# The opening of a decoder layer: layer norm in three pieces, projections by batch and block, and the stacks of group 1 loaded before the attention starts

## The chip, the core and the metric

The kernel runs on one core of a Trainium2 chip. Its engines work from instruction streams of their own and meet only at semaphores: TensorE (PE in the rows, PEld for its weight loads), VectorE (DVE), ScalarE (ACT), GpSimd (POOL), and SyncE (SP), which here issues nearly all transfers. The metric is the device time of one execution in microseconds (us); lower is better.

## The reference

One pre-norm decoder layer on x of shape (2, 1024, 256), in three steps. Only the first one matters for this change.

```python
x = x + attn(layernorm(x))       # 16 heads of 16; a relative bias is added after the softmax; then a norm
x = x + xattn(layernorm(x), ctx) # 77 context rows, masked
x = x + ffn(layernorm(x))        # 8 experts, the best two for each row

# inside attn
q = split_heads(x @ Wq); k = split_heads(x @ Wk); v = split_heads(x @ Wv)
attn = softmax(einsum('bhqd,bhkd->bhqk', q, k) * e ** -0.5)
attn = attn + bias[None]
out = einsum('bhqk,bhkd->bhqd', attn, v)
```

## The kernel before, in words

**The opening stage.** Both batches of x (1,024 rows each, that is 8 tiles of 128 rows) are loaded, each with two transfers. VectorE computes the layer norm of batch 0 and then of batch 1 (`normalise`: statistics of 8 tiles, a square root on ScalarE, a reciprocal, 8 scalings). TensorE turns the normalised tiles in pairs (`turn_pair`, eight pairs), through the two last banks of PSUM. A copy takes every turned pair out: ScalarE for batch 0, VectorE for batch 1 (L1001). ScalarE then writes a second copy of the turned rows in their natural order (`natural`, four copies per batch), which the key and value projections read.

**The projections.** The list `proj` (L325) holds 16 pieces of 512 columns for queries and keys and 8 pieces for values. TensorE works through it over six banks. Each of the 16 query and key pieces, q = 0 to 15, is split into three bf16 parts, by a chain over two engines:

- `first_part(q)`, ScalarE, L784: bank to part 0, rounded to bf16. From q = 4 on it waits until the parts of q - 4 have been written to memory, because `parts` has four buffers.
- `first_rest(q)`, VectorE, L1006: bank minus part 0. `largest(q)`, L1016: the largest size, for a bound.
- `second_part(q)`, ScalarE, L788: the rest rounded to bf16.
- `third_part(q)`, VectorE, L1011: the rest minus part 1.
- SyncE then writes the three parts of q to memory (L433).

VectorE's order is `first_rest(q)`, `largest(q)`, `third_part(q - 1)`. ScalarE's is `first_part(q)`, `second_part(q - 1)`.

**From the projections to the attention.** The parts come back from memory in another layout, as the stacks `q_stk` and `k_stk` of one group of four heads (`load_block`, L423: two transfers per block, six blocks per group). Group 0's blocks are issued between the last writes of parts. After part 15, VectorE works out a bound over all heads; TensorE multiplies it out (`head_bounds`) ahead of the last two value pieces, and VectorE sets a flag. Each engine that has a general path (SyncE, TensorE, VectorE) loads the flag into a register and branches past the general path, which these inputs don't need. SyncE then loads three more rows of group 0's query stack from `shift_parts` (L470). The attention of group 0 waits until the semaphore `stk_in[0]` counts 13 arrivals: 12 blocks and these rows.

**The attention itself** is 64 stages of four heads: scores (L1774), exponentials on ScalarE (L813), values (L1751). Cross attention and the experts follow. Nothing in them is touched by the change.

The order of the work is written out by hand: each engine's instructions run in the order of the program, and a wait holds up everything behind it on its engine. Line numbers name lines of the program before the change, except in what is shown of the change itself.

Of the kernel before, what the change touches and what calls it, by code (L numbers as in the profile page):

```python
# [29 lines left out]
HG = 4  # L30
# [20 lines left out]
VARYING = (0, 0, 2, 4)  # L51
ROUNDS = ((0, 2), (2, 5), (5, 8), (8, 11), (11, 14), (14, 16))
# [16 lines left out]
def decoder_layer(nc, x, ctx_in, mask, wq, wk, wv, rel_rows, attn_g, attn_b, xwq, xwk, xwv, xwu, xbu,  # L69
# [9 lines left out]
    with scope:  # L79
# [193 lines left out]
        x_in = [sem(f"x_in{b}") for b in range(B)]  # L273
# [51 lines left out]
        proj = ([(kind, m, n) for m in range(KC) for kind in "qk" for n in range(4)]  # L325
# [51 lines left out]
        def _(sp):  # L377
            def load_x(b):
                rows = x[b].rearrange("(a c o) f -> o a c f", c=CP, o=2)
                for o in range(2):  # L380
                    sp.dma_start(x_sb[64 * (1 - o):64 * (2 - o), CP * b:CP * (b + 1), :], rows[o]).then_inc(x_in[b], 16)

            def load_weights(dst, src):
                sp.dma_start(dst[:, :, :], src.rearrange("(k p) n -> p k n", p=P)).then_inc(w_in, 16)
# [56 lines left out]
            sp.wait_ge(zero_out, 32)  # L441
            sp.wait_ge(ones_set, 2)
# [5 lines left out]
            with needed(nc.sync, sp, 0):  # L448
                sp.wait_ge(stk_in[0], 16 * (NSTK - 1))
# [12 lines left out]
                sp.wait_ge(shift_out, 16 * B)  # L462

                load_parts(0, 0, 0, stk_again, 0)
                sp.wait_ge(stk_again, 16 * (NSTK - 1))
# [37 lines left out]
            for g in range(NG):  # L503
# [156 lines left out]
        def _(pool):  # L660
# [18 lines left out]
            pool.wait_ge(ones_set, 2)  # L679
# [73 lines left out]
        def _(act):  # L753
# [8 lines left out]
            def natural(b):  # L762

                act.wait_ge(xt_ready[b], CP // 2)
                for k in range(KC):
                    for o in range(2):
                        src = xt_tile[:, k, S * b + 64 * (1 - o):S * b + 64 * (1 - o) + 1]
                        dst = xt_nat[:, k, S * b + o:S * b + o + 1]
                        nc.scalar.copy(dims(dst, [2, CP], [16, 64]), dims(src, [P, CP], [1, 64])).then_inc(nat_ready, 1)

            sqrt_of_var(0, CP)
            for pair in range(CP // 2):
                act.wait_ge(xt_ps, pair + 1)
                nc.scalar.copy(xt_tile[:, :, 2 * P * pair:2 * P * (pair + 1)],
                               ps[:, 6 + pair % 2, :].rearrange("p (k n) -> p k n", k=KC)).then_inc(xt_ready[0], 1)
            sqrt_of_var(CP, NT)
            for b in range(B):
                natural(b)
# [11 lines left out]
            for c, (kind, m, n) in enumerate(proj):  # L790
                if c == v_at[0]:
                    second_part(len(qk_at) - 1)
                if kind == "v":
                    act.wait_ge(proj_ps, c + 1)
                    nc.scalar.copy(v_sb[:, m, 2 * n:2 * n + 2, :],
                                   ps[:, c % PB, :].rearrange("p (t f) -> p t f", t=2)).then_inc(v_ready, 1)
                else:
                    q = qk_at.index(c)
                    first_part(q)
                    if q >= 1:  # L800
                        second_part(q - 1)
# [152 lines left out]
        def _(dve):  # L954
# [21 lines left out]
            def normalise(src, dst, b, eps):  # L976

                for t in range(CP * b, CP * (b + 1)):
                    last = nc.vector.bn_stats(stats[:, t, :], src[:, t, :])
                link(last)  # L980
                for t in range(CP * b, CP * (b + 1)):
                    last = nc.vector.bn_aggr(mv[:, t, :], stats[:, t, :])
                link(last)
                r = rstd[:, CP * b:CP * (b + 1)]
                nc.vector.tensor_scalar(r, mv[:, CP * b:CP * (b + 1), 1], eps, None, ALU.add).then_inc(ln_var, 1)
# [3 lines left out]
                for t in range(CP * b, CP * (b + 1)):  # L989
# [4 lines left out]
            for b in range(B):  # L994
# [346 lines left out]
            def root3(ch):  # L1341
# [3 lines left out]
                else:  # L1345
                    nc.vector.tensor_scalar(rstd[:, rows], mv[:, rows, 1], 1e-5, None, ALU.add).then_inc(ln_var, 1)
                    dve.wait_ge(ln_std, B + 1)
# [229 lines left out]
            for n, (first, end) in enumerate(ROUNDS):  # L1577
# [12 lines left out]
                dve.wait_ge(ln_std, B + n + 2)  # L1590
# [8 lines left out]
        def _(pe):  # L1599
            pe.wait_ge(w_in, 16 * 5)  # L1600
# [19 lines left out]
            def project(c):  # L1620
                kind, m, n = proj[c]
                if c >= PB:
# [3 lines left out]
                    else:  # L1626
                        pe.wait_ge(rest1, qk_at.index(c - PB) + 1)
                if c == 0:
                    pe.wait_ge(xt_ready[0], CP // 2)
                if c == 2:  # L1630
                    pe.wait_ge(xt_ready[1], CP // 2)
                if c == proj.index(("k", 0, 0)):
                    pe.wait_ge(nat_ready, 4 * B)
# [14 lines left out]
            for pair in range(CP // 2):  # L1648
# [546 lines left out]
```

## Time and profile before

| what | us |
|---|---|
| median of three runs | 840.39 |
| the three runs | 2676.09, 839.98, 840.39 |
| the profiled execution: its time | 842.16 |
| the profiled execution: its span, first to last instruction | 840.1 |
| TensorE busy in it | 745.0 (89%) |
| ScalarE, VectorE, GpSimd busy in it | 405.2, 367.7, 139.7 |
| first score matmul of the attention | 70.76 |

The first of the three runs lies far above the other two; the median is one of those two. A row of a timeline gives the start of a group of like instructions, its length, the engine, the line, what was written from what, and behind it in brackets how long the engine had stood idle and what ended that. A row with SPq is the issue of a transfer, not the transfer.

### The profile page before, as it was taken

How to read it: one execution, taken by the hardware profiler on the slowest of the kernel's cores; microseconds unless marked ns; L12 is line 12 of the kernel's file. 1: busy time of each engine (PE TensorE's matmuls, PEld its weight loads, DVE VectorE, ACT ScalarE, POOL GpSimd, SP SyncE). 2: the span in 40 equal slices, each digit the busy share in tenths (PEclk: the TensorE clock that was granted, in tenths of full speed). 3: DMA queues.
4: the chain of work that ended last, by engine and by line, in shares of the span. 5: the costliest groups of instructions: out<-in, count | busy, mean ns of one | idle time of the engine just before them, and what ended most of it. 6: DMA issues, size and time to landing. Idle time of an engine off the chain costs nothing.

```text
span 840.1 us, 17813 instructions
## 1 busy us (share of the span) xinstructions
PE 745.0 (89%) x6653; PEld 437.8 (52%) x6654; DVE 367.7 (44%) x1032; ACT 405.2 (48%) x509; POOL 139.7 (17%) x125
## 2 busy tenths in 40 slices
PE   2997999999999999989877896999999999999820
PEld 1463544554444444445544563667677676676620
DVE  5691221110355255486474450444444444444337
ACT  2556989887889899657254231112112121121113
POOL 5001051010000000200033231233211212212410
PEclk9997999999999999989688798999999999999975
DMA  9677757950202303073247844444444444444443
GB/s 212 155 246 233 233 178 233 293 167 2 78 26 73 96 3 96 12 255 131 76 146 270 288 183 162 116 124 108 119 120 100 126 118 105 125 112 114 77 119 100
DMA packets 81428, 116.16 MB, mean 138 GB/s; under 512 B 11165, under 2 KB 69751, under 8 KB 79029
## 3 DMA queue, kind: packets, MB, share of 16 engines
q1 hardware_dynamic: 74204, 105.79, 40.7%
q0 software_dynamic: 7152, 9.38, 6.7%
q8 instruction: 50, 0.82, 0.4%
q14 instruction: 22, 0.17, 0.1%
HBM read 72.81 MB, written 42.33 MB: 137 GB/s over the span
## 4 chain that ended last, share of the span: by engine, by line
PE 78%; DVE 8%; DMA 4%; issue 3%; ACT 3%; SPq 2%; POOL 2%; POOLq 0%; DVEq 0%; ACTq 0%
PE ps L1774 15%; PE ps L2085 14%; PE ps L2102 14%; PE ps L1751 13%; PE ps L1644 4%; PE ps L2093 3%; PE ps L1910 2%; DMA head_rows<-const_head_rows 1%; PE ps L1789 1%; PE ps L1733 1%; PE ps L1827 1%; PE ps L1949 1%; PE ps L2075 1%; DMA sums_by_row<-arena 1%; PE ps L1979 1%
## 5 line engine op out<-in xcount | busy, mean ns | idle before, releaser
L813 ACT ACTIVATE arena<-ps 128x1024 f32<-128x1024 f32 x256 | 241.0, 1034 | 36.9 <-PE ps L1774 36.3
L1774 PE MATMUL ps<-arena 99*32 99x512 bf16 x2048 | 162.7, 389 | 5.5 <-issue 2.9
L1751 PE MATMUL ps<-arena 128*32 128x256 f32 x2048 | 159.2, 381 | 0.7 <-issue 0.7
L2085 PE MATMUL ps<-arena 128*128 x280 | 129.2, 605 | 0.5 <-ACT arena L924 0.5
L2102 PE MATMUL ps<-arena,xh_tag 128*128 x560 | 126.8, 379 | 1.6 <-DVE xh_tag L1499 1.6
L2102 PEld LDWEIGHTS ps<-arena,xh_tag 128*128 128x128 f32 x560 | 103.7, 190 | 15.0 <-issue 2.3
L924 ACT COPY arena<-ps 128x256 f32<-128x256 f32 x35 | 13.0, 372 | 203.1 <-PE ps L2075 203.1
L731 POOL DMA_INDIRECT sums_by_row<-arena x39 | 60.3, 1547 | 228.6 <-DVE arena L1521 227.3
L1751 PEld LDWEIGHTS ps<-arena 128*32 128x32 f32 x2048 | 65.3, 111 | 52.8 <-issue 2.7
L1494 DVE TENSOR_TENSOR xh_tag<-ps,xh_tag 128x1024 f32<-128x1024 f32 x35 | 42.9, 1225 | 91.9 <-PE ps L2085 91.9
L2085 PEld LDWEIGHTS ps<-arena 128*128 128x128 f32 x280 | 51.8, 195 | 53.0 <-issue 53.0
L1774 PEld LDWEIGHTS ps<-arena 99*32 99x32 bf16 x2048 | 39.0, 95 | 73.4 <-ACT arena L813 50.3
L928 ACT ACTIVATE xh_tag<-xh_tag 128x1024 f32<-128x1024 f32 x35 | 37.0, 1057 | 35.4 <-DVE xh_tag L1494 35.4
L722 POOL DMA_INDIRECT rows_by_expert<-xh_tag,slot x32 | 31.4, 980 | 134.1 <-DVE slot L1395 125.6
L892 ACT ACTIVATE arena<-ps 78x1024 f32<-78x1024 f32 x32 | 32.3, 1020 | 36.8 <-PE ps L1864 36.6
L1519 DVE TENSOR_TENSOR arena<-ps,arena 128x256 f32<-128x256 f32 x35 | 14.9, 424 | 74.2 <-PE ps L2102 69.8
L1499 DVE COPY xh_tag<-ps 128x1024 f32<-128x1024 f32 x35 | 42.7, 1221 | 6.5 <-PE ps L2093 5.8
L2093 PE MATMUL ps<-ident,xh_tag 128*128 128x128 f32 x280 | 37.3, 277 | 4.7 <-PEq L350 2.5
L2093 PEld LDWEIGHTS ps<-ident,xh_tag 128*128 128x128 f32 x280 | 33.3, 143 | 8.7 <-issue 2.9
L1863 PE MATMUL ps<-arena 96*78 96x512 bf16 x64 | 26.6, 415 | 9.5 <-DMA arena<-q_parts 7.7
L692 POOL COPY arena<-arena 128x512 f32<-128x512 f32 x8 | 5.0, 624 | 168.9 <-PE ps L1751 111.9
L1644 PE MATMUL ps<-arena 128*128 128x512 f32 x64 | 30.5, 635 | 1.5 <-DVE arena L1001 0.8
(239 smaller groups left out, 792.4 us busy)
## 6 DMA issues: line engine op xcount, KB each, us to landing
xh_tag<-in_L_ffn_b SPq DMA_DIRECT2D x35, 512.0 KB, 3.7
rows_by_expert<-arena SPq DMA_DIRECT2D x9, 1950.0 KB, 14.6
arena<-in_L_ffn_W SPq DMA_DIRECT2D x16, 1024.0 KB, 10.0
arena<-q_parts SPq DMA_DIRECT2D x96, 128.0 KB, 2.6
arena<-k_parts SPq DMA_DIRECT2D x48, 128.0 KB
q_parts<-arena SPq DMA_DIRECT2D x12, 384.0 KB, 2.6
arena<-rows_by_expert SPq DMA_DIRECT2D x35, 130.0 KB, 2.1
arena<-in_L_ffn_b SPq DMA_DIRECT2D x35, 128.0 KB, 3.0
```

What stands on the lines that cost most here:

```text
L731: nc.gpsimd.indirect_dma_start(out=sums_dram, out_offset=bass.IndirectOffsetOnAxis(ap=rows, axis=0), in_=y_sb[:, buf, :], in_offset=None, ...
L813: nc.scalar.activation(probs_of(stage, h), ps[:, 2 * (u % 2):2 * (u % 2) + 2, :].rearrange("p a n -> p (a n)"), ACT.Exp, scale=float(D) ** ...
L892: nc.scalar.activation(probs2[:, hg % 2, 2 * pr:2 * pr + 2, :], ps[0:CTX + 1, 2 * (u % 2):2 * (u % 2) + 2, :], ACT.Exp, scale=float(DH) ** ...
L928: nc.scalar.activation(hid, hid, ACT.Gelu).then_inc(h_act, 1)
L1494: nc.vector.tensor_tensor(hid, ps[:, 0:2, :].rearrange("p a n -> p (a n)"), b1_row[:, buf, :], ALU.add).then_inc(h_sum, 1)
L1499: nc.vector.tensor_copy(hid_t, ps[:, 4:6, :].rearrange("p a (k n) -> p (a k) n", n=P)).then_inc(ht_ready, 1)
L1644: last = nc.tensor.matmul(bank, w[:, k, P * m:P * (m + 1)], src[:, k, 512 * n:512 * (n + 1)], start=(k == 0), stop=(k == KC - 1))
L1751: last = nc.tensor.matmul(ps[32 * h:32 * h + 32, 4 + half, at:at + 256], v_grp[n % 2][:, kt, h, :], probs_of(stage, h)[:, 256 * part:256 * ...
L1774: last = nc.tensor.matmul(ps[c:c + 32, 2 * (u % 2) + half, :], k_stk[buf][:, h, P * st + c:P * st + c + 32], q_stk[buf][:, h, 512 * half:5 ...
L2085: last = nc.tensor.matmul(ps[:, half, :], xs_t[:, buf, k, :], w1_sb[:, bass.ds(e, 1), k, 512 * half:512 * (half + 1)].squeeze(1), start=(k ...
L2093: last = nc.tensor.transpose(ps[:, 4 + k // 4, P * (k % 4):P * (k % 4 + 1)], hid[:, P * k:P * (k + 1)], ident[:, :])
L2102: last = nc.tensor.matmul(ps[:, 6, 0:D], hid_t[:, k, :], w2_sb[:, bass.ds(e, 1), k, :].squeeze(1), start=(k == 0), stop=(k == HID // P - 1))
```

## The change

Seven edits, all in the opening and on the way from it to the attention:

1. x is loaded and normalised in three pieces: tiles 0 to 3, 4 to 7 and 8 to 15. The weights are counted on the semaphore of the piece that they are needed with, and the identity matrix is loaded first.
2. TensorE no longer waits at its start for all weights. It turns two pairs, projects two pieces, turns two pairs, projects two pieces, then two key pieces, then turns batch 1.
3. `proj` goes by batch, kind and block of 512 columns, both row halves m beside each other: the first eight pieces are all of batch 0.
4. ScalarE takes the turned pairs of batch 1 out as well; VectorE's four copies go. The natural-order copies of batch 1 are spread between the parts of the pieces.
5. ScalarE's order of parts is new: `first_part` of the pieces 0 to 3 ahead of everything, and `first_part(q + 3)` behind `second_part(q)`.
6. GpSimd zeroes the three extra rows of group 0's query stack at the start. The transfer of these rows from `shift_parts` goes; in its place SyncE adds 16 to `stk_in[0]`, at the place where the transfer stood.
7. Group 1's twelve stack transfers are issued right behind the last parts, ahead of SyncE's flag and of that addition.

```diff
+LN_TILES = ((0, CP // 2), (CP // 2, CP), (CP, NT))
...
-        proj = ([(kind, m, n) for m in range(KC) for kind in "qk" for n in range(4)]
+        proj = ([(kind, m, 2 * b + n) for b in range(B) for kind in "qk" for n in range(2) for m in range(KC)]
...
+            sp.dma_start(ident[:, :], consts["ident"]).then_inc(x_in[0], 16)
             load_x(0)
-            sp.dma_start(ident[:, :], consts["ident"]).then_inc(w_in, 16)
-            load_weights(wq_sb, wq)
+            load_weights(wq_sb, wq, x_in[1])
             load_x(1)
-            load_weights(wk_sb, wk)
-            load_weights(wv_sb, wv)
+            load_weights(wk_sb, wk, w_in)
+            load_x(2)
+            load_weights(wv_sb, wv, x_in[2])
...
                 if first <= q < first + 6:
                     load_block(0, 0, 0, stk_in[0], 0, q - first)
+            load_parts(0, 1, 0, stk_in[1], 1)
             sp.wait_ge(zero_out, 32)
-            sp.wait_ge(ones_set, 2)
+            sp.wait_ge(ones_set, 3)
...
+            sp.sem_inc(stk_in[0], 16)
...
-            def load_group(b, g, buf, parts_too=True):
-                if parts_too:
+            def load_group(b, g, buf):
+                if NG * b + g >= 2:
                     load_parts(g // 2, g % 2, b, stk_in[buf], buf)
...
-                load_group(0, g, g % 2, g >= 1)
                 if g == 0:
                     all_parts_out()
+                else:
+                    load_group(0, g, g % 2)
...
+            nc.gpsimd.memset(q_stk[0][96:99, :, :], 0.0).then_inc(ones_set, 1)
...
+            for half in range(2):
+                sqrt_of_var(*LN_TILES[half])
+                turned(2 * half)
+                turned(2 * half + 1)
+            for n in range(4):
+                natural(0, n)
+            sqrt_of_var(*LN_TILES[2])
...
+            for q in range(4):
+                first_part(q)
+            turned(4)
+            turned(5)
+            second_part(0)
+            turned(6)
+            turned(7)
+            for q in range(1, len(qk_at)):
+                second_part(q)
+                if q < 5:
+                    natural(1, q - 1)
+                if q + 3 < len(qk_at):
+                    first_part(q + 3)
...
-            for b in range(B):
-                dve.wait_ge(x_in[b], 32)
-                normalise(x_sb, xh, b, 1e-5)
+            for n, (first, end) in enumerate(LN_TILES):
+                dve.wait_ge(x_in[n], 48)
+                normalise(x_sb, xh, first, end, 1e-5)
...
-            for pair in range(CP // 2, NT // 2):
-                dve.wait_ge(xt_ps, pair + 1)
-                nc.vector.tensor_copy(xt_tile[:, :, 2 * P * pair:2 * P * (pair + 1)],
-                                      ps[:, 6 + pair % 2, :].rearrange("p (k n) -> p k n", k=KC)).then_inc(xt_ready[1], 1)
...
-            for pair in range(CP // 2):
-                turn_pair(pair)
-            for c in range(2):
+            pe.wait_ge(x_in[0], 48)
+            for half in range(2):
+                turn_pair(2 * half)
+                turn_pair(2 * half + 1)
+                project(2 * half)
+                project(2 * half + 1)
+            for c in range(4, PB):
                 project(c)
             for pair in range(CP // 2, NT // 2):
                 turn_pair(pair)
-            for c in range(2, len(proj)):
+            for c in range(PB, len(proj)):
```

The order of ScalarE around the first wait for a buffer of `parts`. L784 and L788 of before are `first_part` and `second_part`. Before, from pieces 0 and 1 to the second part of piece 4:

```order
L784 CAST arena<-ps 128x512 [waits proj_ps] x2
L788 CAST arena<-arena 128x512 [waits rest1]
L784 CAST arena<-ps 128x512 [waits proj_ps]
L788 CAST arena<-arena 128x512 [waits rest1]
L784 CAST arena<-ps 128x512 [waits proj_ps]
L788 CAST arena<-arena 128x512 [waits rest1]
L784 CAST arena<-ps 128x512 [waits parts_out0,proj_ps]
L788 CAST arena<-arena 128x512 [waits rest1]
L784 CAST arena<-ps 128x512 [waits parts_out1,proj_ps]
L788 CAST arena<-arena 128x512 [waits rest1]
```

The first wait for a written buffer (`parts_out0`, for piece 4) stands behind the second parts of pieces 0, 1 and 2. In the change, the same stretch of ScalarE, where L798 is `first_part`, L802 `second_part`, L783 takes a turned pair out and L779 is one natural-order copy:

```order
L798 CAST arena<-ps 128x512 [waits proj_ps] x4
L783 COPY arena<-ps 128x2x256 [waits xt_ps] x2
L802 CAST arena<-arena 128x512 [waits rest1]
L783 COPY arena<-ps 128x2x256 [waits xt_ps] x2
L802 CAST arena<-arena 128x512 [waits rest1]
L779 COPY arena<-arena 128x8x64 [waits xt_ready1]
L798 CAST arena<-ps 128x512 [waits parts_out0,proj_ps]
L802 CAST arena<-arena 128x512 [waits rest1]
L779 COPY arena<-arena 128x8x64 [waits xt_ready1]
L798 CAST arena<-ps 128x512 [waits parts_out1,proj_ps]
L802 CAST arena<-arena 128x512 [waits rest1]
```

The wait for `parts_out0` now stands behind the second parts of pieces 0 and 1 alone, and the second part of piece 2 stands behind that wait.

SyncE from the write of piece 14 to its flag, before (L433 writes parts, L423 loads a stack block, L360 loads the flag):

```order
L433 DMA k_parts<-arena 128x3x512 [waits part2]
L423 DMA arena<-k_parts 16x4096
L423 DMA arena<-q_parts 16x4096
L433 DMA k_parts<-arena 128x3x512 [waits part2]
L360 TENSOR_LOAD flags [waits flag_set,ones_set,zero_out]
```

In the change the write of piece 15 (the second L437) is followed by loads of a stack, of which there are twelve, group 1's:

```order
L437 DMA k_parts<-arena 128x3x512 [waits part2]
L427 DMA arena<-k_parts 16x4096
L427 DMA arena<-q_parts 16x4096
L437 DMA k_parts<-arena 128x3x512 [waits part2]
L427 DMA arena<-k_parts 16x4096
L427 DMA arena<-q_parts 16x4096
```

and only the last two of these twelve are followed by the flag:

```order
L427 DMA arena<-k_parts 16x4096
L427 DMA arena<-q_parts 16x4096
L361 TENSOR_LOAD flags [waits flag_set,ones_set,zero_out]
L362 COMPARE_AND_BRANCH
L457 UNCONDITIONAL_BRANCH [waits parts_out1,parts_out2,parts_out0,parts_out3,stk_in1,stk_in0]
```

The flag, and with it the addition to `stk_in[0]` that the first score waits for, has moved behind twelve issues.

## Rows read from the trace of the kernel before

**Rows 1.** The chain that ended last, 0 to 110 us: start, length, what.

```profile
15.99 3.83 PE ps L1616 x16
...
20.48 5.92 PE ps L1644 x8
...
29.73 24.56 PE ps L1644 x56
...
70.76 0.39 PE ps L1774 x2
71.16 2.93 issue
```

**Rows 2.** Timeline of VectorE: start, length, engine, line, operation, idle time before.

```profile
8.41 2.71 DVE L979 BATCH_NORM_STATS2 stats<-x_sb 128x6 f32<-128x256 f32 x8 [8.41 <-DMA x_sb<-in_x]
11.15 0.64 DVE L982 BATCH_NORM_AGGREGATE mv<-stats 128x2 f32<-128x6 f32 x8
11.83 0.67 DVE L985 TENSOR_SCALAR rstd<-mv 128x8 f32<-128x8 f32 x1
13.01 2.67 DVE L990 TENSOR_SCALAR xh_tag<-x_sb,mv,rstd 128x256 f32<-128x256 f32 x8
...
23.41 0.95 DVE L998 COPY arena<-arena 128x1537 f32<-128x1537 f32 x1
...
33.83 0.69 DVE L1006 TENSOR_TENSOR arena<-ps,arena 128x512 f32<-128x512 f32 x1 [4.16 <-ACT arena L784]
...
63.04 1.28 DVE L1011 TENSOR_TENSOR arena<-arena 128x512 bf16<-128x512 f32 x2
```

**Rows 3.** Timeline of ScalarE in the same stretch.

```profile
17.14 0.59 ACT L774 COPY arena<-ps 128x512 f32<-128x512 f32 x1 [4.40 <-PE ps L1616]
...
29.71 3.66 ACT L769 COPY arena<-arena 128x512 f32<-128x512 f32 x4 [5.52 <-DVE arena L1001]
...
39.58 0.59 ACT L784 CAST arena<-ps 128x512 bf16<-128x512 f32 x1 [1.42 <-DMA q_parts<-arena]
40.06 0.62 ACT L788 CAST arena<-arena 128x512 bf16<-128x512 f32 x1
...
68.71 0.59 ACT L795 COPY arena<-ps 128x512 f32<-128x512 f32 x1 [1.14 <-PE ps L1639]
```

**Rows 4.** Timeline of TensorE's weight loads: the pace of the first projections.

```profile
24.06 0.33 PEld L1644 LDWEIGHTS ps<-arena 128*128 128x128 f32 x1 [0.52 <-issue]
24.91 0.23 PEld L1644 LDWEIGHTS ps<-arena 128*128 128x128 f32 x1 [0.52 <-issue]
25.39 0.19 PEld L1644 LDWEIGHTS ps<-arena 128*128 128x128 f32 x1 [0.24 <-issue]
```

**Rows 5.** Timeline of SyncE's issues, and GpSimd's first work after the opening.

```profile
26.32 3.67 SPq L411 DMA_DIRECT2D arena<-in_L_attn_rel_table  x8
...
30.04 1.30 SPq L414 DMA_DIRECT2D shift_parts<-arena  x2
...
65.57 0.58 SPq L433 DMA_DIRECT2D k_parts<-arena  x1
...
67.61 0.33 SPq L470 DMA_DIRECT2D arena<-shift_parts  x1
...
69.44 0.62 POOL L692 COPY arena<-arena 128x512 f32<-128x512 f32 x1 [56.97 <-ACT arena L795]
69.47 0.54 SPq L423 DMA_DIRECT2D arena<-k_parts  x1
...
77.56 0.59 SPq L423 DMA_DIRECT2D arena<-q_parts  x1
```

**Rows 6.** Issue to landing, us: the four transfers of x; the writes of parts.

```profile
DMA to landing us min/median/max: 5.0/7.8/10.6
...
DMA to landing us min/median/max: 2.5/2.7/4.4
```

**Rows 7.** Windows of TensorE's idle stretch: us, busy by engine, granted clock, DMA share, GB/s.

```profile
73.00:74.00 1.00, 0.00 (x0) 0.00 (x0) 0.00 (x0) 0.00 (x0) 0.00 (x0) 0.50 0.27 90
```

More of the change, by code:

```diff
@@ L270, in decoder_layer @@
         ps = scope.enter_context(nc.psum_tensor("ps", [P, 8, 512], F32))
-        x_in = [sem(f"x_in{b}") for b in range(B)]
+        x_in = [sem(f"x_in{n}") for n in range(len(LN_TILES))]
         w_in, rel_in, table_fill, table_in = sem("w_in"), sem("rel_in"), sem("table_fill"), sem("table_in")
@@ L448, in _ @@
             with needed(nc.sync, sp, 0):
-                sp.wait_ge(stk_in[0], 16 * (NSTK - 1))
+                for buf in range(2):
+                    sp.wait_ge(stk_in[buf], 16 * (NSTK - 1))
                 all_parts_out()
@@ L462, in _ @@
                 sp.wait_ge(shift_out, 16 * B)
-                load_parts(0, 0, 0, stk_again, 0)
-                sp.wait_ge(stk_again, 16 * (NSTK - 1))
-            def load_group(b, g, buf, parts_too=True):
-                if parts_too:
+                sp.dma_start(q_stk[0][96:99, :, :], shift_dram[0, :, 0:HG, :]).then_inc(stk_again, 16)
+                for o in range(2):
+                    load_parts(0, o, 0, stk_again, o)
+                sp.wait_ge(stk_again, 16 * (2 * NSTK - 1))
+            sp.sem_inc(stk_in[0], 16)
+            def load_group(b, g, buf):
+                if NG * b + g >= 2:
                     load_parts(g // 2, g % 2, b, stk_in[buf], buf)
@@ L760, in sqrt_of_var, with natural, turned @@
                 nc.scalar.activation(r, r, ACT.Sqrt).then_inc(ln_std, 1)
-            def natural(b):
+            def natural(b, n):
                 act.wait_ge(xt_ready[b], CP // 2)
[L765 to L771, printed above, removed]
-            for pair in range(CP // 2):
+                k, o = divmod(n, 2)
+                src = xt_tile[:, k, S * b + 64 * (1 - o):S * b + 64 * (1 - o) + 1]
+                dst = xt_nat[:, k, S * b + o:S * b + o + 1]
+                nc.scalar.copy(dims(dst, [2, CP], [16, 64]), dims(src, [P, CP], [1, 64])).then_inc(nat_ready, 1)
+            def turned(pair):
                 act.wait_ge(xt_ps, pair + 1)
                 nc.scalar.copy(xt_tile[:, :, 2 * P * pair:2 * P * (pair + 1)],
-                               ps[:, 6 + pair % 2, :].rearrange("p (k n) -> p k n", k=KC)).then_inc(xt_ready[0], 1)
-            sqrt_of_var(CP, NT)
-            for b in range(B):
-                natural(b)
+                               ps[:, 6 + pair % 2, :].rearrange("p (k n) -> p k n", k=KC)).then_inc(xt_ready[2 * pair // CP], 1)
+            for half in range(2):
[5 more added lines that the diff above has]
+            sqrt_of_var(*LN_TILES[2])
             def first_part(q):
@@ L788, in second_part @@
                 nc.scalar.copy(parts[:, q % 4, 1, :], rest[:, q % 4, :]).then_inc(part1, 1)
[L790 to L801, printed above, removed]
+            for q in range(4):
[11 more added lines that the diff above has]
+                    first_part(q + 3)
+            for n, c in enumerate(v_at):
+                act.wait_ge(proj_ps, c + 1)
+                nc.scalar.copy(v_sb[:, n // 4, 2 * (n % 4):2 * (n % 4) + 2, :],
+                               ps[:, c % PB, :].rearrange("p (t f) -> p t f", t=2)).then_inc(v_ready, 1)
             act.sem_inc(s_free, 2)
@@ L974, in inverse_root, with normalise @@
                     link(nc.vector.scalar_tensor_tensor(out=r, in0=t, scalar=1.5, in1=r, op0=ALU.add, op1=ALU.mult))
-            def normalise(src, dst, b, eps):
-                for t in range(CP * b, CP * (b + 1)):
+            def normalise(src, dst, first, end, eps):
+                for t in range(first, end):
                     last = nc.vector.bn_stats(stats[:, t, :], src[:, t, :])
                 link(last)
-                for t in range(CP * b, CP * (b + 1)):
+                for t in range(first, end):
                     last = nc.vector.bn_aggr(mv[:, t, :], stats[:, t, :])
                 link(last)
-                r = rstd[:, CP * b:CP * (b + 1)]
-                nc.vector.tensor_scalar(r, mv[:, CP * b:CP * (b + 1), 1], eps, None, ALU.add).then_inc(ln_var, 1)
+                r = rstd[:, first:end]
+                nc.vector.tensor_scalar(r, mv[:, first:end, 1], eps, None, ALU.add).then_inc(ln_var, 1)
                 n_ln[0] += 1
@@ L988, in normalise @@
                 link(nc.vector.reciprocal(r, r))
-                for t in range(CP * b, CP * (b + 1)):
+                for t in range(first, end):
                     last = nc.vector.tensor_scalar(dst[:, t, :], src[:, t, :], mv[:, t, 0:1], rstd[:, t:t + 1],
@@ L1589, in _ @@
                 nc.vector.tensor_scalar(r, mv[:, first:end, 1], 4e-5, None, ALU.add).then_inc(ln_var, 1)
-                dve.wait_ge(ln_std, B + n + 2)
+                dve.wait_ge(ln_std, len(LN_TILES) + n + 2)
                 link(nc.vector.reciprocal(r, r))
@@ L1646, in project @@
                 last.then_inc(proj_ps, 1)
-            for pair in range(CP // 2):
-                turn_pair(pair)
-            for c in range(2):
+            pe.wait_ge(x_in[0], 48)
[5 more added lines that the diff above has]
+            for c in range(4, PB):
                 project(c)
```

28 lines of the change are left out of this document (16 added, 12 removed).

## The prediction

> **What bounds the kernel now.** I read the chain of waits first, up to the attention's start, and then each engine's timeline in that stretch. TensorE starts at 15.99, when the weights are there; the first projections begin at 20.48, the other 14 query and key pieces at 29.73, and the first score comes at 70.76 [rows 1]. In between TensorE is not the engine that sets the end. VectorE starts to split the projected pieces at 33.83 and ends with the last third part at 63.04 + 1.28 = 64.32 [rows 2]: 30.5 us for 16 pieces, 1.9 us each. What follows is a fixed tail: a bound, two value pieces, their copy at 68.71 [rows 3], the flag, and the first score 70.76 - 64.32 = 6.44 us behind VectorE's end. The score's eight matmuls then break off after two and go on at 71.16 + 2.93 = 74.09, with "issue" as the cause [rows 1]: no engine and no transfer releases them. So the attention runs from 74.09, which is 9.77 behind VectorE's end. The change lies wholly in front of this point, and what lies behind it waits only for what it produces. I therefore ask at what time the attention starts.
>
> **Part 1: the split starts earlier.** The first 0.5 MB of x landed 5.0 us after its issue, at 5.7 [rows 6]; now the identity is ahead of it and the piece is two transfers of 0.25 MB, so I take 6.2. The norm of 8 tiles takes 2.71 + 0.64 us and then 13.01 - 11.83 = 1.18 us up to the first scaling [rows 2]; of 4 tiles 1.36 + 0.32 + 1.18 = 2.9 us. Scalings are 2.67 / 8 = 0.33 us each [rows 2], so the first pair is there at 9.8. Two pairs at 3.83 / 4 = 0.96 us [rows 1] and a copy of 0.59 [rows 3] give the first projection at 12.5 instead of 20.48.
>
> It gains less than these 8 us, because the new order puts things behind each other. The weight loads of the first projections stand 0.85 us apart until 24.91, and then 0.48 and 0.44 (24.56 us for 56 matmuls) [rows 1, 4]: TensorE ran at half pace for 4.4 us of projections and 8.9 us from its first transpose. Now two pieces (8 matmuls) come ahead of the pairs 2 and 3. If the slow pace follows TensorE's own start it ends between 12.5 + 4.4 = 16.9 and 9.8 + 8.9 = 18.7, and the two pieces end at 18.1 to 19.0; I take 18.5. The Trainium skill, page "TensorE: Matmul & The Clock Gate", section "Part 1: The HAM clock gate", states that the throttled clock is the default and that activity releases it. By that rule the slow stretch moves with the first work, as taken here; with a slow pace up to 24.9 at a fixed time instead, the sum would be 1.8 us higher.
>
> Then two pairs at half of 0.96 (an estimate, full pace) and a copy: 20.1. Four natural-order copies, 3.66 us [rows 3]: 23.8. Only behind them ScalarE takes the square root of the third piece (VectorE waits there), 0.5 us: 24.3. Eight scalings, 2.67 us, and the table fill, 0.95 us [rows 2]: the first subtraction starts at 28.0, **5.8 us earlier** than 33.83. Ends: 26.8 if the slow pace is over by 15, 29.8 if it lasts to 24.9. The third piece of x is not late: all weights, its companion among them, were in by 15.99 [rows 1]. VectorE's four copies that move to ScalarE stood ahead of 33.83 and are in this difference. GpSimd's zeroing is hidden: it idles for 57 us until 69.44 [rows 5].
>
> **Part 2: the split gets slower.** Before, `second_part(q - 1)` stands behind `first_part(q)`, which waits for the write of piece q - 4. Between that write and the third part that it holds up lie three pieces. One turn is: the write, issue to landing 2.5 to 4.4 with a median of 2.7 [rows 6], taken as 2.65 where nothing else is being moved; `first_part` and `second_part`, 39.58 to 40.06 + 0.62 = 1.10 us [rows 3]; the third part, 0.7 us with its wait [rows 2]. That is 4.45 us for three pieces, 1.5 each, below VectorE's own 1.8 (three operations, whose spacing is 1.28 - 0.69 = 0.6 [rows 2]), so VectorE set the pace. Now `first_part(q + 3)` waits for the write of piece q - 1 and stands ahead of `second_part(q + 1)`. The same turn serves only two pieces: **2.2 us each**, above 1.8. VectorE waits in every turn.
>
> The first write is also late. SyncE fills the table behind VectorE's table fill (28.0) with eight issues, 3.67 us, and two more of 1.30 us [rows 5]; it is free at 33.0 and writes part 0 then, though that is done at 31. Third part of piece 2: 33.0 + 4.45 = 37.4. Five more turns to piece 12: 37.4 + 22.3 = 59.7, and 0.9 for the two turns in which group 0's blocks share the queue (3.1 instead of 2.65): 60.6. Piece 13 follows half a turn and that share later, at 63.2; 14 and 15 are no longer held by writes, 1.8 and 0.6 us: the split ends at 65.5, **1.2 us later** than 64.32, so that it takes 37.5 instead of 30.5 us. Ends: 62.5 (start at 26.8, landings at the lowest 2.5) and 70 (start at 29.8, six turns with landings of 3.5).
>
> **Part 3: group 1's stacks stand ahead of the flag.** Before, SyncE had issued the last parts at 65.57 + 0.58 = 66.15, 1.83 behind VectorE's end, and came to the next transfer at 67.61, 1.46 later, with the flag in between [rows 5]. Now twelve issues stand there. The same twelve took 69.47 to 78.15, 8.7 us; at the shortest, 0.54 each, 6.5 us [rows 5]. I take 8.2. SyncE adds to `stk_in[0]` at 65.5 + 1.8 + 8.2 + 1.5 = 77.0. TensorE itself comes to the first score at 65.5 + 6.4 = 71.9, and if the break of 3.3 us (70.76 to 74.09) runs while it waits, it is ready at 75.3. So the addition decides: **77.0, 11.5 us behind VectorE's end instead of 9.77**. The transfer of three rows that is saved gains nothing, since it was issued at 67.61 and a landing of some 2.5 us comes before 70.76. Group 1's stacks come some 8 us early for a group that starts 30 us later. TensorE's granted clock was 0.50 at 73 to 74, that is 1.2 GHz, after its idle stretch [rows 7]; the changed kernel idles there for as long or longer, so the slow start of the attention remains and costs nothing new.
>
> **The sum.** 5.8 earlier, 7.0 longer, 1.7 for SyncE: 77.0 - 74.1 = 2.9 us later. Against the profiled execution that is 842.2 + 2.9 = 845.1; it stood 1.8 above the median of 840.39, so for a median **843.3**.
>
> **Rivals.**
>
> - VectorE keeps setting the pace. That needs a turn under 2 x 1.8 = 3.6 us, so a landing under 1.8; the lowest row is 2.5 [rows 6], which speaks against it. Then the split ends at 28.0 + 30.5 = 58.5, the attention starts at 70.0, 4.1 earlier: 836.3.
> - The addition doesn't decide, as twelve issues on a queue with less traffic take 6.5 us: start at 75.3, 1.2 later: 841.6. The early stacks then do nothing at all, as nobody waited for them.
> - The landings are long. Writes and blocks share the queue, and the row reaches 4.4 [rows 6]. With 3.5 in all turns the split ends at 70, the start is at 81.5, 7.4 later: 847.8. This decides from a landing of 2.8 on.
> - The break of the first score isn't hidden. The row shows it inside eight matmuls, behind a branch, with nothing that releases it [rows 1]. If its 3.3 us begin only when the first matmul is let go, the attention runs from 80.3: 846.6. The Trainium skill, page "Runtime: NRT & Kernel Launch", section "Instruction fetch mechanics", says that a taken branch to a target outside the fetched pages forces a fetch before execution goes on. By that rule the fetch starts at the branch, and TensorE's wait for SyncE covers it; no run so far shows which.
>
> **How the numbers follow.** Forecast 0.50 (its own range 841.9 to 845.5), VectorE's pace 0.10, addition doesn't decide 0.12, long landings 0.16, break not hidden 0.12. The range holds eight in ten from 838.5 to 848.5: it leaves out most of the first rival and the end of the third. Two per cent, 16.8 us, is about what a measurement of this kernel can tell from no change. Faster by that would need a start of the attention at 57, before the split ends in any case here: 0.01. Slower by that needs landings of 4.4 in all six turns (10.5 us more) and the break on top: 0.03. Within: 0.96.
>
> **What would show it.** VectorE's first subtraction near 28 and its last third part near 65.5 confirm parts 1 and 2; a gap ahead of every second L1026, with ScalarE's L798 idle for a transfer of parts, is the turn of two. If VectorE is gapless, part 2 is wrong. TensorE's first score near 77, released by SyncE and not by ScalarE, shows part 3; a break inside its first eight matmuls would be the last rival. The forecast is wrong altogether if the stages behind the start change their length.

## The result, and the profile after

| what | before | after |
|---|---|---|
| median of 10 runs, us | 840.48 | 853.07 |
| ratio, with its 95% interval | | 1.0146 (1.0122 to 1.0171) |
| the profiled execution: its time, us | 842.16 | 851.16 |
| first subtraction of the split (VectorE) | 33.83 | 34.07 |
| last third part ends | 64.32 | 72.04 |
| the attention runs from | 74.09 | 84.53 |

The changed kernel is slower by 1.5%. The forecast was 843.3 with a range up to 848.5, so it missed. The attention starts 10.4 us later and the profiled execution is 9.0 us longer (between the medians it is 12.6 us): the loss lies ahead of the attention. Of the 7.5 us between the start that I gave (77.0) and the one measured, 6.1 are in the first subtraction, which I had put at 28.0.

The chain of waits of the changed kernel, up to the attention (start, length, what), answers to [rows 1]:

```profile
1.99 4.35 DMA x_sb<-in_x
6.37 1.42 DVE stats L998 x4
8.22 0.84 DVE rstd L1004
9.53 6.72 DVE xh_tag L1009 x2
16.39 1.95 PE ps L1630 x8
...
19.01 6.07 PE ps L1662 x8
...
26.66 3.67 ACT arena L779 x4
30.61 2.67 DVE xh_tag L1009 x8
...
42.21 0.58 ACT arena L798
...
78.85 1.75 SPq L427
...
83.25 0.67 SPq L361
84.53 1.07 PE ps L1796 x7
```

Everything up to 8.22 is as early as forecast. Then two scalings take 6.72 us, where eight took 2.67 before [rows 2]. TensorE's first transposes come at 16.39, no earlier than before (15.99) [rows 1]; the 6 us by which TensorE was to start earlier (9.8 in the prediction) are lost in this one row. VectorE's timeline, cut to single instructions where it is slow (the columns are those of [rows 2]):

```profile
8.22 0.83 DVE L1004 TENSOR_SCALAR rstd<-mv 128x4 f32<-128x4 f32 x1
9.32 0.18 DVE L1007 RECIPROCAL rstd<-rstd 128x4 f32<-128x4 f32 x1 [0.27 <-ACT rstd L771]
9.53 3.12 DVE L1009 TENSOR_SCALAR xh_tag<-x_sb,mv,rstd 128x256 f32<-128x256 f32 x1
...
12.57 3.68 DVE L1009 TENSOR_SCALAR xh_tag<-x_sb,mv,rstd 128x256 f32<-128x256 f32 x1
...
18.65 0.17 DVE L1004 TENSOR_SCALAR rstd<-mv 128x4 f32<-128x4 f32 x1
```

No wait is shown: the instructions themselves are long. L1004 takes 0.83 us on 4 columns, and 0.17 when it comes again at 18.65. GpSimd's timeline of the same stretch tells what stands beside them:

```profile
5.51 3.51 POOL L687 MEMSET arena<- 3x4096 bf16 x1
8.96 3.53 POOL L688 MEMSET arena<- 3x4096 bf16 x1
12.44 3.66 POOL L689 MEMSET arena<- 3x4096 bf16 x1
```

These are the three fills of three partitions; the first is the zeroing that the change adds. They end at 9.02, 12.49 and 16.10. L1004 ends at 9.05, the two long scalings at 12.65 and 16.25. Each long instruction of VectorE ends within 0.16 us behind a fill.

The trace of the kernel before has the same pattern once. Its second fill (the first runs from 5.51) is

```profile
8.96 3.51 POOL L678 MEMSET arena<- 3x4096 bf16 x1
```

It ends at 12.47, and the addition L985 of [rows 2], 0.67 us long on 8 columns, ends at 12.50. The same addition takes 0.17 us at 19.02, where no fill runs.

The split and its tail answer to [rows 2, 3, 5]. VectorE's first and last steps, and its first waits for ScalarE's second parts:

```profile
34.07 0.68 DVE L1021 TENSOR_TENSOR arena<-ps,arena 128x512 f32<-128x512 f32 x1
...
43.35 0.69 DVE L1026 TENSOR_TENSOR arena<-arena 128x512 bf16<-128x512 f32 x1 [3.23 <-ACT arena L802]
...
47.80 0.69 DVE L1026 TENSOR_TENSOR arena<-arena 128x512 bf16<-128x512 f32 x1 [0.67 <-ACT arena L802]
...
52.50 0.69 DVE L1026 TENSOR_TENSOR arena<-arena 128x512 bf16<-128x512 f32 x1 [0.91 <-ACT arena L802]
...
70.76 1.28 DVE L1026 TENSOR_TENSOR arena<-arena 128x512 bf16<-128x512 f32 x2
```

ScalarE's and TensorE's rows that go with them:

```profile
42.21 0.58 ACT L798 CAST arena<-ps 128x512 bf16<-128x512 f32 x1 [3.55 <-DMA q_parts<-arena]
...
84.53 1.90 PE L1796 MATMUL ps<-arena 99*32 99x512 bf16 x16 [8.13 <-SPq L474]
```

VectorE has ten such waits, 8.1 us together; before, it had none for a second part. From 52.50 on one stands ahead of every third part but the last two, and not ahead of every second one as I had written; two pieces together take 4.45 to 5.2 us all the same. The split takes 72.04 - 34.07 = 38.0 us (30.5 before, 37.5 forecast). The first score is released by SyncE's addition (L474), 84.53 - 72.04 = 12.5 us behind VectorE's end (9.77 before, 11.5 forecast), and its matmuls don't break off.

### The profile page after: what moved, and what is told of

It reads as the page before. It is cut to its first block, busy times and chain, and to the rows that moved or that the text cites. A ratio compares the mean times of both kernels' runs of the same rounds, so it can differ in the third digit from the quotient of the medians.

```text
span 849.3 us, 17825 instructions
## 1 busy us (share of the span) xinstructions
PE 744.8 (88%) x6653; PEld 432.8 (51%) x6654; DVE 372.7 (44%) x1030; ACT 406.4 (48%) x514; POOL 143.4 (17%) x126
## 4 chain that ended last, share of the span: by engine, by line
PE 74%; DVE 10%; DMA 5%; ACT 4%; SPq 3%; issue 2%; POOL 2%; POOLq 0%; ACTq 0%; DVEq 0%
PE ps L1796 15%; PE ps L2107 14%; PE ps L2124 14%; PE ps L1773 13%; PE ps L2115 3%; PE ps L1932 2%; DMA q_parts<-arena 2%; PE ps L1811 1%; SPq L427 1%; DVE xh_tag L1009 1%; PE ps L1755 1%; PE ps L1849 1%; PE ps L1971 1%; PE ps L2097 1%; DMA sums_by_row<-arena 1%
## 5 line engine op out<-in xcount | busy, mean ns | idle before, releaser
L1662 PE MATMUL ps<-arena 128*128 128x512 f32 x64 | 32.2, 647 | 4.6 <-DVE arena L1021 3.2
## 6 DMA issues: line engine op xcount, KB each, us to landing
arena<-in_L_ffn_W SPq DMA_DIRECT2D x16, 1024.0 KB, 10.4
```

The source lines that it names most:

```text
L1662: last = nc.tensor.matmul(bank, w[:, k, P * m:P * (m + 1)], src[:, k, 512 * n:512 * (n + 1)], start=(k == 0), stop=(k == KC - 1))
```

## The experiments

Theory: GpSimd's fills hold VectorE's scalings, and that is the whole miss of part 1; parts 2 and 3 stand as forecast. The rival for part 1 was that the order of transfers holds x or the weights back. Each ratio below is against runs of the kernel before on the same chip.

### The fills wait for the norm

```diff
             nc.gpsimd.memset(v2_sb, 0.0)
+            pool.wait_ge(xh_ready, NT)
             nc.gpsimd.memset(q_stk[0][96:99, :, :], 0.0).then_inc(ones_set, 1)
```

> The changed kernel, with GpSimd's three fills of three-row blocks (3.5 us each) held back until all 16 tiles are scaled. Theory: a fill that runs on GpSimd holds VectorE's scalings, so without it the first four take 1.4 us instead of 7.4, everything behind comes 6 us earlier, the attention starts at 78.5 instead of 84.5, and the time is 1.007 of the kernel before instead of 1.0146. Rival: the scalings are held by the transfers of the smaller pieces of x; then nothing moves: 84.5 and 1.0146.

845.73 us, ratio 1.0055 (1.0031 to 1.0079). VectorE's timeline of this kernel, in which L1010 is the scaling and L1005 the addition to the variance:

```profile
8.30 0.17 DVE L1005 TENSOR_SCALAR rstd<-mv 128x4 f32<-128x4 f32 x1
...
8.96 1.38 DVE L1010 TENSOR_SCALAR xh_tag<-x_sb,mv,rstd 128x256 f32<-128x256 f32 x4
...
12.76 1.38 DVE L1010 TENSOR_SCALAR xh_tag<-x_sb,mv,rstd 128x256 f32<-128x256 f32 x4
```

With the same transfers, four scalings take 1.38 us instead of 7.36. The first projection starts at 12.45 (12.5 in the prediction), the first subtraction at 27.84 (28.0), the last third part ends at 65.76 (65.5), and the attention starts at 78.03, 6.5 us earlier than in the changed kernel. The transfers as a cause fall.

### Only the added fill waits

The zeroing goes behind the two old fills, with the same wait; these stay at the start.

```diff
-            nc.gpsimd.memset(q_stk[0][96:99, :, :], 0.0).then_inc(ones_set, 1)
             nc.gpsimd.memset(k_stk[0][96:99, :, :], 1.0).then_inc(ones_set, 1)
             nc.gpsimd.memset(k_stk[1][96:99, :, :], 1.0).then_inc(ones_set, 1)
+            pool.wait_ge(xh_ready, NT)
+            nc.gpsimd.memset(q_stk[0][96:99, :, :], 0.0).then_inc(ones_set, 1)
```

> The changed kernel; of GpSimd's three fills over three partitions only the added one (the zeroing) goes last and waits until VectorE has written the last normalised tile; the two that the kernel before has too stay at 5.5 to 12.5. Question: of the 6.2 us by which the fills hold the first subtraction back, how much is the added fill's, and how much comes from the earlier norm, which now meets the two old fills. Theory (each fill holds whatever scaling meets it until its own end): L1004 is held until 9.0, the first scaling until 12.6, the other three scalings are free, so that the four end at 13.7 instead of 16.9: 3.2 us back of 6.2. First subtraction at 30.7 to 31.2, attention at 80.9 to 81.8, 849 to 850.5 us, ratio 1.010 to 1.0115. Rival (the added fill is the whole cost, as the old ones cost nothing in the kernel before): four scalings end at 10.4, first subtraction at 27.8, attention at 78, ratio 1.0055.

849.82 us, ratio 1.0103 (1.0073 to 1.0133). Rows of VectorE and of GpSimd:

```profile
9.54 4.07 DVE L1010 TENSOR_SCALAR xh_tag<-x_sb,mv,rstd 128x256 f32<-128x256 f32 x4
...
29.42 0.96 DVE L1018 COPY arena<-arena 128x1537 f32<-128x1537 f32 x1
29.56 4.26 POOL L690 MEMSET arena<- 3x4096 bf16 x1 [17.06 <-DVE xh_tag L1010]
```

The four scalings end at 13.61 (13.7 expected). TensorE starts at 13.12, against 16.39 with all fills early and 9.84 with none: **3.3 us are the added fill's, and 3.3 come from the two old fills, which the earlier norm now meets.** The first subtraction (30.29) and the start (80.28) came 0.4 and 0.6 us ahead of what I expected, TensorE's first eight projection matmuls having taken 5.58 us instead of 6.07.

The last two rows show the hold the other way round: VectorE's copy runs from 29.42 to 30.38, the fill starts at 29.56 and takes 4.26 us instead of 3.5, about as much longer as the copy still had to run (0.82).

The Trainium skill, page "SBUF — State Buffer", section "Who interferes with whom", says that VectorE and GpSimd share a pair of ports as an exclusive lock: when VectorE works in a mode that uses both of its port pairs, whichever issues first has the shared one for its whole instruction, and the other blocks fully; copies and `tensor_scalar` are among the operations that it names as able to take it, under conditions on their operands. The trace agrees with the lock, though no row shows a mode: scalings, an addition and a copy were held or did the holding, in both directions; the statistics and the reciprocal, which ran beside the same fills, kept their lengths (1.41 and 0.18 us).

### The same fill in the kernel before

```diff
+            nc.gpsimd.memset(q_stk[0][96:99, :, :], 0.0).then_inc(ones_set, 1)
             nc.gpsimd.memset(k_stk[0][96:99, :, :], 1.0).then_inc(ones_set, 1)
             nc.gpsimd.memset(k_stk[1][96:99, :, :], 1.0).then_inc(ones_set, 1)
```

with the count in the two waits on `ones_set` raised from 2 to 3.

> The kernel before, with only the new zeroing of three rows added on GpSimd ahead of its two fills, so that fills run up to 16.0 instead of 12.5. Theory: VectorE's first scaling, at 13.0 in the kernel before, is held to 16.0; the attention starts 3 us later, at 77, and the time is 1.0036. Rival (transfers of the pieces): x is loaded as before, so nothing is held: 74.1 and 1.000.

840.91 us, ratio 0.9992 (0.997 to 1.0014): no 3 us. The hold is there, VectorE's first eight scalings taking 5.34 us instead of 2.67, but the attention starts at 72.53, 1.6 us earlier than in the kernel before. The reason stands in TensorE's timeline:

```profile
16.56 3.49 PE L1617 MATMUL ps<-ident,xh_tag 128*128 128x128 f32 x16 [16.56 <-DVE xh_tag L991]
20.73 3.70 PE L1645 MATMUL ps<-arena 128*128 128x512 f32 x8 [0.67 <-ACT arena L775]
```

TensorE starts 0.57 us later than in [rows 1], not 2.7: there it waited until 15.99 for the weights and the constants counted with them, which hides the rest. And its first eight projection matmuls ran at full pace, 3.70 us instead of 5.92. Whether the fill or chance did that, a second profile of the same kernel was to tell:

> The kernel before with the zeroing fill added ahead of its two fills, as once above, for a second look at TensorE. There its first eight projections took 3.70 us, where the kernel before and the one with ScalarE three pieces ahead took 5.92 and 5.52. If the pace follows from the opening (the transposes there stood still for a moment as VectorE was held), they take 3.5 to 4.2 us again and the attention starts at 72 to 73.5. If it is chance from execution to execution, any value from 3.5 to 6.4 us is open, and over 5 us is the likelier, as eight of the nine profiled executions so far were; the attention then starts at 74.5 to 77.5, at or behind that of the kernel before (74.1). In either case VectorE's first eight scalings take about 5.3 us.

One profile, 842.91 us. TensorE again:

```profile
16.56 3.79 PE L1617 MATMUL ps<-ident,xh_tag 128*128 128x128 f32 x16 [16.56 <-DVE xh_tag L991]
21.03 5.96 PE L1645 MATMUL ps<-arena 128*128 128x512 f32 x8 [0.68 <-ACT arena L775]
```

Half pace, and a start at 74.70, 0.6 us behind the kernel before: so the 3.70 doesn't follow from the program, and what it follows from stays open. The same fill that costs 3.3 us in the changed kernel costs 0.6 in the one before by this profile, and nothing that stands out of the scatter by the times. I had expected 3 because I took the scalings as TensorE's only condition.

### ScalarE's order: two pieces ahead, and three in the kernel before

The changed kernel with `first_part` two pieces ahead:

```diff
-            for q in range(4):
+            for q in range(3):
                 first_part(q)
...
-                if q + 3 < len(qk_at):
-                    first_part(q + 3)
+                if q + 2 < len(qk_at):
+                    first_part(q + 2)
```

> The changed kernel, with ScalarE's first parts two pieces ahead of the second parts instead of three, so that a second part waits for a write three pieces back. Theory (turn of two): the split takes 31 to 32 us instead of 38, the attention starts at 78, and the time is 1.007. Rival: the split is slow because the writes land late on a shared queue whatever the order; then it gains less than 1 us and VectorE still waits in every second piece.

848.32 us, ratio 1.0081 (1.0062 to 1.0101). The split takes 67.17 - 34.27 = 32.9 us instead of 38.0 and the attention starts at 79.09, 5.4 earlier, each some 1 us behind the 31 to 32 and 78 that I had expected. VectorE's waits in the split (line, what it waited for: us in total, times, longest), first of the changed kernel:

```profile
DVE arena L1026 <- ACT arena L802: 8.1, 10, 3.2
```

and of this one:

```profile
DVE arena L1021 <- ACT arena L798: 3.4, 4, 1.9
```

The ten waits for second parts are gone; four for first parts are left. In the split of the kernel before, which is 2.4 us shorter, there are two of these, 1.4 us together.

The opposite edit gives the kernel before the change's order, and nothing else:

```diff
-            for c, (kind, m, n) in enumerate(proj):
-                ...
-                    first_part(q)
-                    if q >= 1:
-                        second_part(q - 1)
+            for q in range(4):
+                first_part(q)
+            second_part(0)
+            for q in range(1, len(qk_at)):
+                second_part(q)
+                if q + 3 < len(qk_at):
+                    first_part(q + 3)
```

The copies of the value pieces follow in a loop of their own.

> The kernel before with one edit: ScalarE's copies of the projections go in the order of the change, four first parts at the start and then second_part(q) ahead of first_part(q+3), in place of first_part(q), second_part(q-1). Nothing else moves. Theory (the order itself slows the split, as it binds two pieces to one turn): from the first subtraction to the end of the last third part VectorE takes 36 to 38.5 us instead of 30.5; VectorE waits for ScalarE's second parts ahead of about every other piece; the attention starts 5.5 to 8 us later, at 79.5 to 82; 846 to 849 us, a ratio of 1.007 to 1.009. Rival (the split is slow in the changed kernel for another reason, such as the projections by batch and block or ScalarE's turned copies, and the order alone does nothing): the split stays at 30 to 31.5 us, start at 73 to 75, 840.5 us, ratio 1.000.

846.46 us, ratio 1.0066 (1.0043 to 1.0089). VectorE's waits:

```profile
DVE arena L1010 <- ACT arena L788: 5.8, 10, 1.0
```

The same ten waits in a kernel that had none. The split takes 68.70 - 33.19 = 35.5 us, 5.0 more. That is 0.5 under what I expected, and the start (77.82) 1.7 under, since the first write isn't late here (the longest wait is 1.0 us, not 3.2) and the split began 0.6 earlier. The order is the cause: it costs about 5 us in either kernel.

### Group 1's stacks behind the addition again

```diff
-            load_parts(0, 1, 0, stk_in[1], 1)
...
-                if NG * b + g >= 2:
+                if NG * b + g >= 1:
```

The general path's loads, which these inputs don't take, go back to one group as well.

> The changed kernel, with group 1's twelve stack transfers back behind the addition that lets the attention start. Theory: SyncE's issues set the start; without them TensorE's own path does, 9.77 behind VectorE's last third part at 72.0, so 81.8 instead of 84.5, with the break of 3 us in the first score visible again; 1.011. Rival: the issues were beside another wait; the start stays at 84.5.

851.82 us, ratio 1.0116 (1.0071 to 1.0161). TensorE's first score:

```profile
80.85 1.90 PE L1793 MATMUL ps<-arena 99*32 99x512 bf16 x16 [5.28 <-issue]
```

9.63 us behind VectorE's end (71.22) instead of 12.5, and no longer released by SyncE. Of the 3.7 us by which the start is earlier, 1.0 lies in TensorE's pace (the first eight projection matmuls took 5.12 us). So the early stacks cost 2.7 to 2.9 us in the profiled executions; the times alone don't show it, as the interval of this ratio overlaps that of the changed kernel (1.0122 to 1.0171). Behind the start they earn nothing that stands out: from the first exponential to the last it is 272.1 us in the changed kernel, 273.5 in this one, 273.0 in the one with late fills (which keeps the early stacks) and 272.3 in the kernel before (which has late ones).

### All three mends together, and two attempts to go further

> The changed kernel with three edits at once: GpSimd's three fills over three partitions wait until VectorE has written the last normalised tile; group 1's stacks are loaded behind the addition again; ScalarE's order runs two pieces ahead instead of three. Theory (the three costs found one by one add up): first subtraction at 27.5 to 28.5 (first edit), split 32 to 33.5 us, so VectorE ends its last third part at 60 to 62, and the attention starts 9.6 us behind that, at 69.5 to 71.5, against 74.1 of the kernel before; 836 to 838 us, ratio 0.994 to 0.997. Rival (the edits hide one another: once the split ends early, the transfers of the parts or TensorE's stall on its first scores decide the start): start at 73 to 75, 840 to 841 us, ratio 0.999 to 1.001.

838.78 us, **ratio 0.9970 (0.9952 to 0.9988)**. The three edits above in one kernel; VectorE and TensorE:

```profile
27.60 0.68 DVE L1019 TENSOR_TENSOR arena<-ps,arena 128x512 f32<-128x512 f32 x1
...
69.97 1.90 PE L1794 MATMUL ps<-arena 99*32 99x512 bf16 x16 [5.25 <-issue]
```

The start is 14.6 us earlier than in the changed kernel, where the edits one by one gave 6.5 + 5.4 + 3.7 = 15.6: they nearly add up. The kernel now beats the one before, by 0.3%, at the weak end of what I expected.

Next, ScalarE's square root for the third piece, for which VectorE still waits 3.6 us here, goes ahead of the turned copies of pairs 2 and 3 (the text on record calls them tiles):

```diff
             for half in range(2):
                 sqrt_of_var(*LN_TILES[half])
+                if half == 1:
+                    sqrt_of_var(*LN_TILES[2])
                 turned(2 * half)
...
-            sqrt_of_var(*LN_TILES[2])
```

> The kernel of the run before this one, and ScalarE takes the square root of the third piece's variance ahead of its turned copies of tiles 2 and 3, not behind them. Theory (VectorE's wait of about 6 us for that root stands on the path to the split): VectorE's scalings of the last piece start 3 to 6 us earlier, the first subtraction at 22 to 25.5, the attention at 66 to 69; 833 to 836 us, ratio 0.991 to 0.995. Rival (TensorE's projections of batch 0 decide the first subtraction, whose pieces come at their own pace): the scalings come earlier, but the first subtraction stays within 1 us of the run before this one, and so does the time.

839.28 us, ratio 0.9974 (0.9957 to 0.9992). The scalings come 2.8 us earlier (21.35), the first subtraction 1.3 (26.29), but the attention starts 2.9 us later, at 72.83. Neither theory said so. ScalarE's and TensorE's rows show what the root now does there:

```profile
20.87 0.21 ACT L769 ACTIVATE rstd<-rstd 128x8 f32<-128x8 f32 x1 [8.23 <-DVE rstd L1003]
20.99 1.05 ACT L781 COPY arena<-ps 128x512 f32<-128x512 f32 x2
...
22.09 8.83 PE L1661 MATMUL ps<-arena 128*128 128x512 f32 x16 [3.15 <-ACT arena L781]
```

ScalarE stands still for VectorE's variance, with the turned copies queued behind it, and TensorE waits for those; its next projections also took 8.83 us instead of 7.45. The medians of the two kernels are 0.5 us apart, so the later start is shown for this execution alone. Last, the root between the turned copies and the natural-order ones, and the second part of the first piece ahead of batch 1's copies:

```diff
                 turned(2 * half + 1)
+            sqrt_of_var(*LN_TILES[2])
             for n in range(4):
                 natural(0, n)
-            sqrt_of_var(*LN_TILES[2])
...
+            second_part(0)
             turned(4)
             turned(5)
-            second_part(0)
```

> The kernel with three edits, and two steps of ScalarE's moved: the square root of the third piece stands between the turned copies of tiles 2 and 3 and the four copies in natural order (3.66 us), not behind these, and the second part of the first piece stands ahead of batch 1's turned copies. Theory (VectorE's wait of 3.6 us for that root goes without a delay to TensorE's copies, which is what the root further ahead cost): the first subtraction at 25.2 to 26.2 instead of 27.60, the first third part 1.5 to 2.5 us earlier, the attention at 67.5 to 69 instead of 69.97; 835 to 837.5 us, ratio 0.993 to 0.996. Rival (TensorE's pieces at 0.43 us a product of 512 columns and the landings of the parts set the middle of the split): the first subtraction is earlier, the end of the split and the start of the attention stay within 0.5 us; ratio 0.996 to 0.998.

836.89 us, ratio 0.9958 (0.9937 to 0.9978). The first subtraction is at 25.14 and the first third part at 27.53, 2.5 us earlier each, but the split ends at 60.73 and the attention starts at 70.75, 0.4 and 0.8 us later than with the three mends alone. The rival holds for the end of the split and misses the start, which it had within 0.5 us too. After its early start VectorE waits for the second part of the second piece, which ScalarE takes behind batch 1's turned copies:

```profile
31.99 0.69 DVE L1024 TENSOR_TENSOR arena<-arena 128x512 bf16<-128x512 f32 x1 [2.58 <-ACT arena L800]
```

The intervals of the two kernels overlap, and the trace shows no gain of the last over the one with three mends.

## Why the prediction was wrong, step by step

- **The step that failed: "GpSimd's zeroing is hidden: it idles for 57 us until 69.44".** It asked whether GpSimd had time, and not whom it would hold. The fills cost 6.2 us in the first subtraction (34.07 against 27.84 without) and 6.5 at the start. The evidence stood in the trace of the kernel before: the addition L985 of [rows 2], 0.67 us instead of 0.17, ended 0.03 us behind a fill. I took it into the 1.18 us of the norm's tail as if it belonged to the arithmetic; undisturbed, that tail is 8.96 - 8.30 = 0.66 us. I had no rival for a hold, so the range stopped at 848.5.
- **The rest of part 1 held**, as the run without early fills shows: first projection 12.45 (12.5), two pieces through at 12.45 + 6.40 = 18.85 (18.5), first subtraction 27.84 (28.0). The half pace moved with TensorE's first work instead of lasting to 24.9: from 20.46 that run took 7.45 us for 16 matmuls, 0.47 each. The Trainium skill, page "TensorE: Matmul & The Clock Gate", section "Part 1: The HAM clock gate", says that the clock is throttled by default and that activity releases it. The records don't show this pace as a clock: the granted clock is 1.00, that is 2.4 GHz, in every window from 14 to 30 us of the kernel before and from 9 to 24 us of the run without early fills. So the step came out right in time, and its cause stays open. One step was off without effect: the third piece of x was late, as VectorE waited 2.49 us, until 16.62, for the value weights counted with it; its wait of 3.93 us for the root covers that.
- **Part 2 held.** Turn of two: 43.35, 47.80 and 52.50 are 4.45 and 4.7 apart (4.45 forecast); the split takes 38.0 us (37.5). The first write came at 39.14, 5.0 us behind VectorE's table fill, as forecast. That VectorE keeps the pace is refuted. So are long landings as the cause: the sixteen writes land 2.5 to 3.4 us after their issue, with a median of 2.8, where that rival had 3.5 in every turn; and with two pieces ahead the split is 5 us shorter though the median there is 3.1.
- **Part 3 held in kind, and was 1.0 us short in size.** The addition decides (the score's row names SPq L474), 12.5 us behind VectorE's end instead of 11.5. The last write is out at 74.30; the twelve issues and the flag from there to the first score took 10.2 us, where I had 8.2 + 1.5; the other 0.5 us are in the last write, 2.3 us behind VectorE's end instead of 1.8. One issue took 1.75 us instead of 0.59. The first score doesn't break off: its sixteen matmuls run from 84.53 without a gap, behind a wait of 8.13 us. The Trainium skill, page "Runtime: NRT & Kernel Launch", section "Instruction fetch mechanics", says that a taken branch to a target outside the fetched pages forces a fetch; that the break is such a fetch, and that the wait covers it, fits the trace and isn't shown. In the run with late stacks there is no break inside the score either; a stall of 5.28 us with "issue" as its cause stands in front of it, which may hold it.
- **The sum.** Fills 6.1, split 0.5, tail 1.0: the start is 7.5 us later than forecast. On the profiled execution that gives 845.1 + 7.5 = 852.6, and 851.16 was measured. I had then taken 1.8 us off for the median, as the profiled execution before stood that far above it; after, it stands 1.9 below its median of 853.07. Nothing here says why single executions scatter by 2 us; the pace of TensorE's first projections is a part of it that can be seen.

## What to carry to other kernels

Work given to an idle engine is free only if nobody is held by it: look at what runs beside it at its new place, and for an instruction that is longer than its like and ends together with one on another engine. When a stage is pulled forward, ask what it will now run beside, as half of what the fills cost here came from two that had been there all along. And with a ring of buffers, count how many pieces one round trip serves before issuing further ahead; here one more piece ahead made every round trip serve one piece less.

## What the runs showed of the hardware that was not expected

- A fill of 3 partitions by 4,096 bf16 takes GpSimd 3.5 us, and a scaling of 0.40 us on VectorE that meets it ends 0.15 to 0.16 us behind the fill (after 3.12 and 3.68 us). It works in the other direction too (the fill of 4.26 us).
- TensorE's first eight projection matmuls of 512 columns took 5.1 to 6.4 us in 11 of 12 profiled executions and 3.70 in one, with the same program in two cases (3.70 and 5.96). What decides that was not found; between those two the attention's start differs by 2.2 us.
